# A six-layer attention and feed-forward stack: the layer normalization's root taken off VectorE's shared one, its row of work reordered, and new weights split in other places

## The edit

The variances plus epsilon go to a tile of their own (`var_eps`, one VectorE instruction within the step), GpSimd raises them to the power of minus one half (`invert`), and the diagonals read that, with semaphores of their own. `roots` keeps the 64 columns of q and k. The lists of all four engines are reordered around it. The splits of new weights stand one by one between the other pieces.

```diff
+            nc.gpsimd.memset(minus_half[:], -0.5)
...
+            def invert(t):
+                pool.wait_ge(eps_added, t + 1)
+                need_apart(pool, dg_ready, t)
+                nc.gpsimd.tensor_tensor(rstd[:], var_eps[:], minus_half[:], ALU.pow).then_inc(rstd_ready, 1)
...
-            def roots(n, t, F, C):
-                lo, hi = 0 if F else NORMS, NORMS + TT if C else NORMS
...
-                rsqrt(nc, step_v, v, s, y, root_ready)
-                wait_apart(dve, cleared, root_ready, n + 1)
+            def roots(n):
+                v, t, y = (nrm[:, i, :] for i in range(3))
+                dve.wait_ge(norm_done, (n + 1) * (NUN // 2))
+                need(dve, scaled, n * NUN)
+                step_v.then_wait(nc.vector.tensor_scalar(v, v, NORM_FLOOR, None, ALU.max))
+                rsqrt(nc, step_v, v, t, y, root_ready)
+
+            def add_epsilon(t):
+                dve.wait_ge(var_ready, t + 1)
+                need(dve, rstd_ready, t)
+                nc.vector.tensor_scalar(var_eps[:], tb[:, 0, 0:TT], EPS, None, ALU.add).then_inc(eps_added, 1)
...
-            def diagonals(r, n):
-                act.wait_ge(root_ready, n)
+            def diagonals(r):
+                act.wait_ge(rstd_ready, r + 1)
```

More of the change, by code:

```diff
@@ L672, in build_layers @@
         part = sb("part", [P, NUN, UW])
-        nrm = sb("nrm", [P, 3, NUN * UH + TT])
+        nrm = sb("nrm", [P, 3, NUN * UH])
+        var_eps = sb("var_eps", [P, TT])
+        minus_half = sb("minus_half", [P, TT])
+        rstd = sb("rstd", [P, TT])
         qT = sb("qT", [P, QC, T])
@@ L706, in build_layers @@
             sem("xs_ready"), sem("raw_ready"), sem("squared"), sem("turned"), sem("added"), sem("norm_done"))
+        eps_added, rstd_ready = sem("epsilon_added"), sem("rstd_inverted")
         root_ready, scaled, tq_ready, tq_copied = sem("root_ready"), sem("qk_scaled"), sem("qkT_ready"), sem("qkT_copied")
@@ L892, in step @@
                 later = first is not None and not (isinstance(first, int) and first == 0)
+                t = n - 2
                 if F:
@@ L903, in step @@
                     apply_norms(n-1, 3, F)
+                    apply_norms(n-1, 4, F)
                 if F:
                     add_turned(n, 0)
-                    add_turned(n, 1)
                 if A:
-                    apply_norms(n-1, 4, F)
                     apply_norms(n-1, 5, F)
                     apply_norms(n-1, 6, F)
+                    apply_norms(n-1, 7, F)
+                if later:
+                    split_low(first, 2)
                 if F:
+                    add_turned(n, 1)
                     add_turned(n, 2)
-                if A:
-                    apply_norms(n-1, 7, F)
+                    add_turned(n, 3)
+                if later:
+                    split_low(first, 3)
+                if C:
+                    invert(t)
                 if F:
-                    add_turned(n, 3)
                     add_turned(n, 4)
                 if later:
-                    for k in range(3, WPARTS):
-                        split_low(first, k)
+                    split_low(first, 4)
                 if following is not None:
-                    for k in range(3):
-                        split_low(following, k)
+                    split_low(following, 0)
                 if F:
                     add_turned(n, 5)
+                if later:
+                    split_low(first, 5)
+                if following is not None:
+                    split_low(following, 1)
+                if F:
                     add_turned(n, 6)
@@ L979, in copy_oT @@
                 nc.scalar.activation(dst, src, ACT.Copy).then_inc(ot_copied, 1)
-            def diagonals(r, n):
-                act.wait_ge(root_ready, n)
+            def diagonals(r):
+                act.wait_ge(rstd_ready, r + 1)
                 for i in range(TT):
-                    last = nc.scalar.activation(dg[:, i, :], idf[:], ACT.Copy, scale=nrm[:, 2, NORMS + i:NORMS + i + 1])
+                    last = nc.scalar.activation(dg[:, i, :], idf[:], ACT.Copy, scale=rstd[:, i:i + 1])
                 last.then_inc(dg_ready, 1)
@@ L1029, in step @@
                 bt = (b + B - 2) % B
+                if A:
+                    copy_values(a, 2)
                 if C:
@@ L1032, in step @@
                     copy_oT(t, 1)
-                if A:
-                    copy_values(a, 2)
+                if E:
+                    diagonals(r)
                 if C:
@@ L1039, in step @@
                     copy_values(a, 3)
-                if E:
-                    diagonals(r, n)
                 if F:
                     square(n, 0)
-                    square(n, 1)
+                if E:
+                    gelu(r, 0)
                 if A:
                     copy_qk(a, 0)
-                if E:
-                    gelu(r, 0)
+                if F:
+                    square(n, 1)
+                if following is not None:
+                    split_high(following, 0)
                 if A:
@@ L1052, in step @@
                     gelu(r, 1)
-                if F:
-                    square(n, 2)
                 if A:
@@ L1058, in step @@
                 if F:
-                    square(n, 3)
+                    square(n, 2)
+                if C:
+                    align(t, bt)
                 if E:
                     gelu(r, 2)
-                if C:
-                    align(t, bt)
+                if A:
+                    copy_qk(a, 4)
                 if later:
@@ L1067, in step @@
                     probs(a, 0)
-                    copy_qk(a, 4)
+                if F:
+                    square(n, 3)
+                if following is not None:
+                    split_high(following, 1)
+                if A:
                     copy_qk(a, 5)
+                    copy_qk(a, 6)
+                    probs(a, 1)
+                    copy_pT(a, 0)
+                    copy_qk(a, 7)
                 if F:
                     square(n, 4)
[L1072 to L1078, removed]
                 if A:
@@ L1086, in step @@
                     split_high(first, 5)
-                if following is not None:
-                    for k in range(3):
-                        split_high(following, k)
                 if A:
@@ L1093, in step @@
                 if F:
-                    square(n, 6)
+                    square(n, 5)
+                if following is not None:
+                    split_high(following, 2)
                 if A:
@@ L1098, in step @@
                 if F:
+                    square(n, 6)
+                    square(n, 7)
                     copy_values(n, 0)
-                    square(n, 7)
                     copy_values(n, 1)
@@ L1144, in sum_squares @@
             def sum_squares(n, u):
+                if u == 0:
+                    need(dve, root_ready, n)
                 dve.wait_ge(squared, n * NUN + u + 2)
@@ L1210, in step @@
                     scale_rotation(first, 1)
+                if E:
+                    norm_x(r)
                 if C:
                     add_attention(t, bt)
-                if E:
-                    norm_x(r)
                 if F:
                     rotate(n, 0)
-                    rotate(n, 1)
                 if E:
@@ L1220, in step @@
                 if F:
-                    sum_squares(n, 0)
+                    rotate(n, 1)
                 if E:
@@ L1224, in step @@
                 if F:
+                    sum_squares(n, 0)
                     rotate(n, 2)
-                    rotate(n, 3)
-                if A:
-                    center(a, 0)
                 if E:
@@ L1231, in step @@
                 if A:
+                    center(a, 0)
                     center(a, 1)
                 if F:
+                    rotate(n, 3)
+                    sum_squares(n, 2)
+                if E:
+                    add_ffn(r, br)
+                if F:
                     rotate(n, 4)
-                    sum_squares(n, 2)
-                    rotate(n, 5)
                 if A:
                     take_o(a, 0)
-                if E:
-                    add_ffn(r, br)
-                if A:
                     center(a, 2)
@@ L1244, in step @@
                     center(a, 3)
+                if C:
+                    add_epsilon(t)
                 if F:
-                    sum_squares(n, 4)
+                    rotate(n, 5)
                 if A:
@@ L1253, in step @@
                 if F:
+                    sum_squares(n, 4)
                     rotate(n, 7)
                     sum_squares(n, 6)
-                if F or C:
-                    roots(n, t, F, C)
-                assert step_a.here == (A_BODY if A else 0) and step_v.here == (V_BODY if F or C else 0)
+                    roots(n)
+                assert step_a.here == (A_BODY if A else 0) and step_v.here == (V_BODY if F else 0)
```

(38 more changed lines are left out.)

## The computation

```python
def attn_layer(x, Wqkv, qs, ksc, Wo):            # 16 heads of 64
    q, k, v = split(x @ Wqkv)
    q = l2norm(q) * qs
    k = l2norm(k) * ksc
    q = q * cos * scale + rotate_half(q) * sin * scale
    k = k * cos * inv + rotate_half(k) * sin * inv
    return local_attention(q, k, v) @ Wo

def ffn_layer(x, g, bln, W1, b1, W2, b2):
    mu = x.mean(-1, keepdims=True)
    var = ((x - mu) ** 2).mean(-1, keepdims=True)
    xn = (x - mu) / jnp.sqrt(var + 1e-05) * g + bln
    a, gate = split(xn @ W1 + b1)
    return a * gelu(gate) @ W2 + b2

for i in range(6):
    x = attn_layer(shift_tokens(x), ...) + x
    x = ffn_layer(shift_tokens(x), ...) + x
```

## Where the time went without the edit

| what | us |
|---|---|
| median of three runs | 2020.75 |
| the profiled execution: its own time | 2018.66 |
| its span | 2016.9 |
| TensorE matmuls busy in the span | 1811.5 (90%) |
| VectorE busy | 1695.0 (84%) |
| ScalarE busy | 1319.8 (65%) |
| GpSimd busy | 1111.7 (55%) |
| ScalarE idle ahead of the diagonals (L984), until the roots (L106) were there, 350 to 1950 us | 87.5, 46 times |
| VectorE idle ahead of `gate` (L1193), until GELU was there, same stretch | 16.9, 33 times |
| granted TensorE clock, mean of the span | 0.935 |

### Profiler output for the unedited kernel

How to read it: one execution, slowest core, us unless ns; L and a number is a source line. 1 busy time by engine, 2 the same in 40 slices (tenths; PEclk the granted TensorE clock), 3 DMA queues, 4 the chain that set the end, 5 groups by cost and what they waited for, 6 DMA issues and landing times. The chain is left out here.

```text
span 2016.9 us, 84907 instructions
## 1 busy us (share of the span) xinstructions
PE 1811.5 (90%) x33945; PEld 1442.8 (72%) x33945; DVE 1695.0 (84%) x3046; ACT 1319.8 (65%) x2564; POOL 1111.7 (55%) x1424
## 2 busy tenths in 40 slices
PE   4888872488999999999999999999999999999985
PEld 3555551367887788878888878888788887888874
DVE  6898885577898889889898989889898989888863
ACT  3676661255767676777777776767677677767662
POOL 3000000574757675767667685767766677757640
PEclk8797775599999999999999999999999999999996
DMA  2000000110101110111101021110111010110100
GB/s 70 11 20 31 20 34 19 59 53 22 37 21 35 62 49 25 30 37 60 49 18 37 18 79 31 36 37 18 46 63 37 18 37 19 48 41 27 37 20 22
DMA packets 27876, 72.25 MB, mean 36 GB/s; under 512 B 7155, under 2 KB 12702, under 8 KB 27038
## 3 DMA queue, kind: packets, MB, share of 16 engines
q1 hardware_dynamic: 25726, 70.29, 11.7%
q10 hardware_dynamic: 2080, 1.05, 0.2%
HBM read 21.22 MB, written 5.37 MB: 13 GB/s over the span
## 5 line engine op out<-in xcount | busy, mean ns | idle before, releaser
L876 POOL TENSOR_TENSOR part<-cs 128x256 f32<-128x256 f32 x384 | 281.1, 732 | 420.0 <-DVE cs L1142 420.0
L1142 DVE TENSOR_TENSOR cs<-rawb,rots 128x1024 f32<-128x1024 f32 x384 | 461.3, 1218 | 54.0 <-ACT sq L940 47.4
L885 POOL TENSOR_TENSOR part<-part,nrm 128x512 f32<-128x512 f32 x384 | 396.3, 1058 | 43.6 <-DVE nrm L106 43.6
L877 POOL TENSOR_TENSOR part<-cs 128x256 f32<-128x256 f32 x384 | 281.3, 733 | 0.0
L940 ACT ACTIVATE sq<-rawb 128x512 f32<-128x512 f32 x384 | 231.8, 604 | 74.7 <-PE rawb L1303 74.1
L1146 DVE TENSOR_REDUCE nrm<-sq 128x16 f32<-128x1024 f32 x192 | 231.9, 1208 | 0.0
L1327 PE MATMUL wide<-idf,part 128*128 128x128 f32 x1536 | 225.8, 275 | 4.5 <-ACT qT L949 4.0
L961 ACT ACTIVATE pr<-pr 128x512 f32<-128x512 f32 x192 | 121.7, 634 | 151.2 <-DVE pr L1168 151.1
L1327 PEld LDWEIGHTS wide<-idf,part 128*128 128x128 f32 x1536 | 182.1, 141 | 49.3 <-issue 17.6
L1301 PE MATMUL rawb<-wh,xh 128*128 128x512 f32 x384 | 196.6, 512 | 18.8 <-POOL wl L867 12.2
L1372 PEld LDWEIGHTS wide<-V,pT 64*32 64x32 f32 x12288 | 138.5, 106 | 68.5 <-issue 68.4
(11 more groups left out here) (209 smaller groups left out, 3944.6 us busy)
## 6 DMA issues: line engine op xcount, KB each, us to landing
V<-V SPq DMA_DIRECT2D x96, 390.0 KB, 4.0
stage<-w_qkv_dram SPq DMA_DIRECT2D x6, 1536.0 KB, 9.6
V<-V SPq DMA_DIRECT2D x48, 130.0 KB, 3.6
scratch<-g_osb SPq DMA_DIRECT2D x8, 512.0 KB, 2.6
wo<-w_o_dram SPq DMA_DIRECT2D x6, 512.0 KB, 10.1
w<-w_dram SPq DMA_DIRECT2D x6, 384.0 KB, 3.1
w<-w_dram SPq DMA_DIRECT2D x6, 192.0 KB, 3.0
g_oc<-scratch SPq DMA_DIRECT2D x32, 32.0 KB
```

The lines of the kernel that those rows point to most:

```text
L876: nc.gpsimd.tensor_tensor(dst[:, :, 0, :], c[:, :, 0, :], s[:, :, 1, :], ALU.add)
L877: nc.gpsimd.tensor_tensor(dst[:, :, 1, :], c[:, :, 1, :], s[:, :, 0, :], ALU.add).then_inc(added, 1)
L885: nc.gpsimd.tensor_tensor(p3, p3, nrm[:, 2, UH * u:UH * u + UH].unsqueeze(2).to_broadcast([P, UH, HD]), ALU.mult).then_inc(scaled, 1)
L1142: nc.vector.tensor_tensor(dst, src, tab, ALU.mult).then_inc(turned, 1)
```

## A guess before measuring

The prediction took the loop with VectorE's waits behind the shared roots to set step length: 2020.75 us less 34 (waits) and 4 (single-piece splits) gives about 1983 us, range 1945 to 2018 us.

## On the chip

Change in run time: +1.0%.

The changed kernel takes 2040.34 us (median of five runs, 2032.48 to 2041.83) against 2020.75 us before: a ratio of 1.0101, 95% interval 1.0072 to 1.013. It is slower by 1%, where 1983 us was forecast.

A forecast was written before the change was run, and what follows sets the result against it.

The forecast's parts named there:

- a layer start was longer than the step behind it by 2.5 us: At five layer boundaries: first step takes 34.47 us, next 31.96, so 12.5 us in all, partly new rotary tables, which stay.
- splitting the weights in single pieces: At the layer boundaries: splitting new weights piece by piece may give back a third of 12.5 us, 4 us.
- VectorE's waits of 52 us behind the roots: VectorE's waits for output projection (34.1 us) and spread diagonals (17.8 us) set step length; two thirds, 34 us, come back.
- The way to the other side: ScalarE runs gelu0 and a copy before square1, delaying rotate1: about 28 us lost, 2049 us; slower by over 0.5%: chance 0.11.
- the power on GpSimd: The power runs on GpSimd, which has slack, taking the feed-forward block out from behind the roots; no separate size given.
- the diagonals are ready early: TensorE spreads the early diagonals within the output projection; part of the 34 us expected back.
- norm_x follows the roots: On VectorE, norm_x fills the time it waited for the output projection; part of the 34 us expected back.

## Review

### Why the prediction was wrong

The main cause of the slowdown is two longer stalls of TensorE in the step that begins a layer, in most cases with a stretch at half clock behind each. Such a step takes 40.95 us instead of 34.95 (average of the four from the third layer on; the second layer's start, 39.31 and 39.09 us, didn't change), and all five together are 23.8 us longer, more than the 18.0 us by which the span grew. Part of that is idle time and part the clock: one fall of the clock costs about 1.7 us, by the kernel before, where a layer start with the same 1.77 us idle time took 36.13 us with a fall and 34.46 and 34.47 us without. Undone singly, the two stalls give 3.2 and 2.9 us per layer start; undone together, 5.9 us, and the kernel takes 2013.60 us, 0.997 of the kernel before (0.994 to 1.0), instead of 2040.34 us.

- The second stall is the one the change makes with its new order on GpSimd. The power for the layer normalization stands ahead of low weight parts 4 and 5 and waits for its variances; GpSimd sat idle 5.09 us, the last 3.9 of them with both high parts done, low part 4 began at 927.44 us, and TensorE waited 2.08 us for it. With the two low parts ahead of the power the kernel took 2024.53 us.
- The first goes with the new order on TensorE. hidden0 now stands ahead of the first two transposes of q and k, which used to cover part of the wait for norm_x; and norm_x waits for the new layer's rotary tables on VectorE, in both kernels: its result was there 4.8 us behind the last root instruction in either. So the longer stall comes from TensorE's side, which had less to do ahead of hidden0; that order itself was not put back. TensorE idled 3.39 us instead of 1.77, and the granted clock fell to 0.50. With norm_x ahead of the tables, on the same work, the idle time was 1.03 and 1.34 us, the clock held, and the kernel took 2027.03 us.

The prediction said that a layer start was longer than the step behind it by 2.5 us, 12.5 us over five, and that splitting the weights in single pieces would give back a third of that, 4 us. The 2.5 us was read at one start; over all five the kernel before has 18.3 us above its ordinary steps. This step failed by sign and size, and it put at nothing what the new orders do to TensorE in such a step: the layer starts cost 23.8 us more, and the steps that end a layer 5.0 us more. At such an end (n = 15) the high parts taken one by one on ScalarE stand ahead of squares and exponentials: TensorE waited 0.63 us for ScalarE's exponential, and VectorE 0.68 and 0.79 us for squares. That is read in the trace and was not tried apart.

The prediction said that VectorE's waits of 52 us behind the roots set the length of a step and that two thirds, 34 us, would come back. This failed too: the 30 ordinary steps went from 32.16 to 32.11 us. The waits did go. But of the first one, 0.83 us, 0.53 us stay, put down to issue, though the spread was finished 1.9 us before VectorE's last root instruction ended, and the projection at about the same time as it. And other waits took the rest: from 350 to 1950 us VectorE's waits for squares grew from 47.4 to 92.2 us and those for gelu from 16.9 to 24.4, with 18.3 us of issue ahead of norm_x; in five ordinary steps VectorE idled 11.9 us before (4.1 for the projection, 2.1 for the spread root, 3.1 for squares, 1.4 for scores, 1.2 for gelu) and 13.1 us after (7.7 for squares, 2.6 issue, 1.9 for gelu, 0.9 for scores).

The way to the other side that the prediction named, square1 behind gelu0, did occur, with a wait of 0.61 us, but it is not why the kernel is slower: with square1 and rotate1 back in front the kernel took 2040.33 us, the wait for gelu0 growing by what the wait for square1 lost. That the 2049 us given for that way lies near the measured 2040 is luck.

What was right: the power on GpSimd costs next to nothing (0.67 us of an engine with slack), the diagonals are ready early, and norm_x follows the roots. None of it shortens a step, because the ordinary step isn't set by one wait. With 1.1 us less of root on VectorE it fell by 0.4 us, with eight matmuls less on TensorE (1.2 us less busy) by 0.15 us. Which loop through the engines closes it is left open; the runs show only that neither TensorE's work alone nor VectorE's alone does, and less work for ScalarE or GpSimd was not tried.

### What to carry to other kernels

Before an instruction that waits is put into an in-order engine's list, look at what stands behind it in the rare steps too (first and last of a layer), not in the ordinary step alone: here 4 steps of 51 decided the outcome. Keep ready work ahead of a waiting one, and price an idle TensorE with the slow stretch that can follow it. A gap that the profile puts down to a wait is a bound on what can be won, not the gain: ask which wait comes next, and take a piece of work away to see what it is worth.

### What the runs showed that was not expected

- The length of an idle time didn't settle alone whether TensorE's clock fell. Behind 1.77 us it held at two layer starts of the kernel before and fell at a third; behind 2.08 us it fell in the changed kernel at n = 16 and held with the shorter root, at the same place (1.00 from 915.7 to 920.0 us); behind 1.94 us it held. It fell behind every idle time of 3.25 to 3.39 us at a layer start of the changed kernel, and held behind 1.03 and 1.34 us with 1.5 us of matmuls between. With the shorter root the layer start without a fall took 36.56 us, the next one, with about the same idle times and two falls, 39.67.
- Behind the 2.08 us at n = 16 the clock fell only after work had resumed (0.78 in 928.7 to 930.0 us, 0.52 in 930.0 to 933.0 us).
- A TensorE shown 99% busy (158.05 of 160.00 us) had slack: with eight matmuls less per 32 us step it showed 95% (151.87 us), and the step was 0.15 us shorter.
- The same VectorE instructions vary: the last one of the root is shown with 0.22 us in one kernel and 0.74 us in another, while the next one starts 0.75 and 0.76 us behind its start; the scaling of norm_x takes 0.45, 0.97 and, at a layer start, 1.16 us. What stretches them was not tried.
